# Mixture-of-experts stage: seven of seventeen 256-row tiles become 128-row tiles in whole fp32 products

## The diff under test

Expert counts are rounded up to 128 rows instead. Ten tiles keep 256 rows and the split products. Seven tiles have 128 rows, at the end of the slot space, for the experts with an odd number of 128-row units; they take fp32 weights straight from `raw` and fp32 rows and activations, one plain fp32 matmul per block, and nothing is split. The order of work sets each small tile between large ones (numbers from 10 on are small). `raw` of a small tile is free once its down-product is done. The loops over tiles are unrolled, and `ffn` computes slots and the expert of each tile for the two sizes. The core of the diff:

```diff
-TILES = (2 * N - NEXP) // TILE + NEXP
+UNITS = (2 * N - NEXP) // 128 + NEXP
+SMALLS = NEXP - 1
+BIGS = (UNITS - SMALLS) // 2
+TILES = BIGS + SMALLS
+SLOTS = BIGS * TILE + SMALLS * 128
+ORDER = (0, 1, 10, 2, 11, 3, 12, 4, 5, 13, 6, 14, 7, 15, 8, 9, 16)
...
@@ experts, sync: load @@
                 for f in range(FC):
-                    wait(sp, S["a_ready"], s * FC + f - FC + 1)
+                    if split(s - 1):
+                        sp.wait_ge(S["a_ready"], (s - 1) * FC + f + 1)
+                    elif has(s - 1):
...
@@ experts, scalar: body @@
                     act.wait_ge(S["h_ps"], n + 1)
-                    act.activation(gate[:, f % 2, :], ps_h[f % 4][:, 0, :], ACT.Silu,
+                    wait(act, S["a_ready"], n - 1)
+                    t = 128 * SIZE[s]
+                    act.activation(gate[:, f % 2, 0:t], ps_h[f % 4][:, 0, 0:t], ACT.Silu,
                                    bias=raw[f][:, 3 * D:3 * D + 1]).then_inc(S["gate_ready"], 1)
...
@@ experts, vector: body @@
+                    t = 128 * SIZE[s]
+                    product = act_f[:, f % 2, :] if LARGE[s] else a32[f % 4][:, :]
+                    dve.scalar_tensor_tensor(product, ps_h[f % 4][:, 1, 0:t], raw[f][:, 3 * D + 1:3 * D + 2],
+                                             gate[:, f % 2, 0:t], ALU.add, ALU.mult).then_inc(S["a_ready"], 1)
...
@@ experts, tensor: up and down @@
+                        if LARGE[s]:
+                            for i, x in ((HI, HI), (HI, LO), (LO, HI)):
+                                ins = pe.matmul(ps_h[f % 4][:, h, :], w1[f % 4][:, i, at], xT[LARGES[s] % U][:, x, c, :],
+                                                start=(c == 0 and i == x), stop=(c == 3 and i == LO))
+                        else:
+                            ins = pe.matmul(ps_h[f % 4][:, h, 0:128], raw[f][:, at], x32[LITTLE[s] % U][:, c, :],
+                                            start=(c == 0), stop=(c == 3))
...
+                else:
+                    pe.wait_ge(S["a_ready"], s * FC + f + 1)
+                    pe.matmul(ps_y[0][:, :], a32[f % 4][:, :], raw[f][:, 2 * D:3 * D],
+                              start=False, stop=last).then_inc(S["chunk_done"], 1)
```

More of the change, by code:

```diff
@@ L24 @@
 ACT = mybir.ActivationFunctionType
+AXIS = mybir.AxisListType
 N, D, E = 1250, 512, 40000
@@ L968, in route @@
         onesq = sb("onesq2", [NG, NG])
-        tile_no = sb("tile_no", [1, TILES])
-        tile_f = sb("tile_f", [1, TILES])
+        big_row = sb("big_row", [1, TILES + 1])
+        odd_row = sb("odd_row", [1, SMALLS])
+        reach = sb("reach", [1, TILES, NEXP - 1])
+        reach_odd = sb("reach_odd", [1, SMALLS, NEXP - 1])
+        by_pair = sb("by_pair", [1, TILES])
+        by_odd = sb("by_odd", [1, 4, SMALLS])
         s1 = [sb(f"s1_{k}", [NG, D]) for k in range(2)]
@@ L986, in route @@
         hit = sb("hit", [NG, NEXP, 2 * G])
+        odd = sb("odd", [NG, NEXP, 2 * G])
         rank = sb("rank2", [NG, NEXP, 2 * G])
-        small = sb("small2", [NG, 5, NEXP])
+        small = sb("small2", [NG, 9, NEXP])
         zeros = sb("zeros2", [NG, 2 * G])
-        zero_slots = sb("zero_slots", [128, TILE * D // 128])
-        cnt_i = sb("cnt_i2", [NG, 2, NEXP], I32)
+        zero_slots = sb("zero_slots", [128, 3 * D])
+        cnt_i = sb("cnt_i2", [NG, 3, NEXP], I32)
         pos = sb("pos2", [NG, 2 * G])
@@ L1023, in _ @@
             sp.wait_ge(S["zeros_set2"], 1)
-            slots = scratch["x_slots"].rearrange("(k p f) d -> k p (f d)", p=128, k=TILES)
-            for i in range(TILES):
+            slots = scratch["x_slots"].rearrange("(k p f) d -> k p (f d)", p=128, f=3)
+            for i in range(SLOTS // 384):
                 sp.dma_start(slots[i], zero_slots[:, :]).then_inc(S["filled2"], 16)
@@ L1034, in _ @@
             pool.memset(zeros[:, :], 0.0).then_inc(S["set2"], 1)
-            pool.iota(tile_no[:, :], [[TILE, TILES]], base=0, channel_multiplier=0,
+            pool.iota(big_row[:, 0:BIGS], [[TILE, BIGS]], base=0, channel_multiplier=0,
                       allow_small_or_imprecise_dtypes=True).then_inc(S["set2"], 1)
-            pool.wait_ge(S["set2"], 5)
+            pool.iota(big_row[:, BIGS:TILES + 1], [[TILE, (SMALLS + 1) // 2], [0, 2]], base=TILE * BIGS,
+                      channel_multiplier=0, allow_small_or_imprecise_dtypes=True).then_inc(S["set2"], 1)
+            pool.iota(odd_row[:, :], [[-128, SMALLS]], base=128 * (SMALLS - 1), channel_multiplier=0,
+                      allow_small_or_imprecise_dtypes=True).then_inc(S["set2"], 1)
+            pool.wait_ge(S["set2"], 7)
             pool.affine_select(out=tri[:, :], in_=onesq[:, :], compare_op=ALU.is_ge,
                                fill=0.0, base=-1, pattern=[[1, NG]], channel_multiplier=-1).then_inc(S["tri_set"], 1)
-            pool.wait_ge(S["filled2"], 16 * TILES)
+            pool.wait_ge(S["filled2"], 16 * (SLOTS // 384))
             pool.wait_ge(S["x3_done"], G)
@@ L1118, in _ @@
             link(dve.tensor_copy(choice[:, :, :], topi[:, :, 0:2].rearrange("p g i -> p i g")))
-            dve.wait_ge(S["set2"], 5)
+            dve.wait_ge(S["set2"], 7)
             chosen = choice[:, :, :].rearrange("p i g -> p (i g)")
@@ L1135, in _ @@
             dve.wait_ge(S["prefixed2"], 1)
[L1136 to L1146, removed]
+            link(dve.tensor_scalar(cnt_i[:, 0, :], ps_cnt[:, 1, :], 127.0, None, ALU.add))
@@ new lines, in _ @@
+            dve.tensor_scalar(cnt_i[:, 1, :], cnt_i[:, 0, :], TILE_BITS, TILE_BITS,
+                              ALU.logical_shift_right, ALU.logical_shift_left)
+            link(dve.tensor_scalar(cnt_i[:, 2, :], cnt_i[:, 0, :], 128, None, ALU.bitwise_and))
+            link(dve.tensor_copy(small[:, 1:3, :], cnt_i[:, 1:3, :]))
+            dve.tensor_tensor_scan(small[:, 3, :], small[:, 1, :], zeros[:, 0:NEXP], 0.0, ALU.add, ALU.add)
+            link(dve.tensor_tensor_scan(small[:, 4, :], small[:, 2, :], zeros[:, 0:NEXP], 0.0, ALU.add, ALU.add))
@@ new lines, in _, with by_expert @@
+            link(dve.tensor_tensor(small[:, 5:7, :], small[:, 3:5, :], small[:, 1:3, :], ALU.subtract))
+            dve.scalar_tensor_tensor(small[:, 7, :], ps_cnt[:, 0, :], -1.0, small[:, 5, :], ALU.add, ALU.add)
+            dve.scalar_tensor_tensor(small[:, 8, :], ps_cnt[:, 0, :], -1.0, small[:, 1, :], ALU.mult, ALU.add)
+            link(dve.tensor_tensor(small[:, 0, :], small[:, 3, :], small[:, 6, :], ALU.add))
+            def by_expert(k):
+                return small[:, k, :].unsqueeze(2).to_broadcast([NG, NEXP, 2 * G])
@@ new lines, in _ @@
+            dve.tensor_scalar(small[:, 0, :], small[:, 0, :], -1.0, float(SLOTS - 128), ALU.mult, ALU.add)
+            link(dve.tensor_tensor(odd[:, :, :], rank[:, :, :], by_expert(8), ALU.is_gt))
+            dve.tensor_tensor(odd[:, :, :], odd[:, :, :], by_expert(0), ALU.mult)
+            link(dve.tensor_tensor(rank[:, :, :], rank[:, :, :], by_expert(7), ALU.add))
+            link(dve.tensor_tensor(rank[:, :, :], rank[:, :, :], odd[:, :, :], ALU.add))
+            link(dve.tensor_tensor(rank[:, :, :], rank[:, :, :], hit[:, :, :], ALU.mult))
@@ L1151, in _, with reached @@
                             ).then_inc(S["slots_ready"], 1)
[L1152 to L1156, removed]
+            def reached(rows, k, n):
+                return (rows.unsqueeze(2).to_broadcast([1, n, NEXP - 1]),
+                        small[0:1, k, 1:NEXP].unsqueeze(1).to_broadcast([1, n, NEXP - 1]), ALU.is_ge)
+            dve.tensor_tensor(reach[:, :, :], *reached(big_row[:, 0:TILES], 5, TILES))
+            dve.tensor_tensor(reach_odd[:, :, :], *reached(odd_row[:, :], 6, SMALLS))
+            link(dve.tensor_scalar(by_odd[:, 1, :], odd_row[:, :], small[0:1, 4, NEXP - 1:NEXP], None, ALU.is_lt))
+            dve.tensor_reduce(by_pair[:, :], reach[:, :, :], AXIS.X, ALU.add)
+            link(dve.tensor_reduce(by_odd[:, 0, :], reach_odd[:, :, :], AXIS.X, ALU.add))
+            link(dve.tensor_tensor(by_odd[:, 2, :], by_odd[:, 0, :], by_pair[:, BIGS:TILES], ALU.subtract))
+            link(dve.tensor_tensor(by_odd[:, 3, :], by_odd[:, 2, :], by_odd[:, 1, :], ALU.mult))
+            link(dve.tensor_tensor(by_pair[:, BIGS:TILES], by_pair[:, BIGS:TILES], by_odd[:, 3, :], ALU.add))
+            link(dve.tensor_copy(plan["tile_expert"][:, :], by_pair[:, :]))
         @block.scalar
@@ L1164, in _ @@
             groups(act, linear)
-            act.wait_ge(S["set2"], 5)
+            act.wait_ge(S["set2"], 7)
             act.wait_ge(S["var2"], 1)
@@ L1197, in _ @@
             pe.wait_ge(S["params_in"], 16 * 5)
-            pe.wait_ge(S["set2"], 5)
+            pe.wait_ge(S["set2"], 7)
             groups(pe, linear)
@@ L1232, in experts @@
     FC = FF // 128
-    J = TILE // 128
     U = 2
-    ROUNDS = (TILES - 1) // U
     LAG = 2
@@ L1238, in experts @@
     HI, LO = 0, 1
+    LARGE = [k < BIGS for k in ORDER]
+    SIZE = [2 if large else 1 for large in LARGE]
```

(149 more changed lines are left out.)

## The program it belongs to

```python
def _L0_ffn_ref(x, router_w, router_b, fc1_w, fc1_b, fc2_w, fc2_b):   # x: (1, 1250, 512), 8 experts, h = 1024
    logits = jnp.einsum('btd,ed->bte', x, router_w) + router_b
    topk_val, topk_idx = jax.lax.top_k(logits, 2)
    weights = jax.nn.softmax(topk_val, axis=-1)
    onehot = jax.nn.one_hot(topk_idx, n_experts, dtype=x.dtype)
    cw = jnp.einsum('btk,btke->bte', weights, onehot)
    h = jnp.einsum('btd,efd->btef', x, fc1_w) + fc1_b
    h1, h2 = jnp.split(h, 2, axis=-1)
    a = jax.nn.silu(h1) * h2
    y = jnp.einsum('bteh,edh->bted', a, fc2_w) + fc2_b
    return jnp.einsum('bted,bte->btd', y, cw)
```

## The kernel as it stood

| | before |
|---|---|
| time, median of 3 runs (lowest to highest) | 2218.18 us (2217.57 to 2219.42) |
| profiled execution: its time, its span | 2219.74 us, 2218.0 us |
| busy share of the span: PE, PEld, DVE, ACT, POOL | 90%, 69%, 80%, 72%, 47% |
| HBM read, written | 284.00 MB, 29.99 MB |
| raw weights, DMA issues | 136 of 769.0 KB |
| expert stage, from its first load to the last store issued | 1547.23 to 2167.86 us |

### Profiler output for the unedited kernel

The page is one execution under the profiler, slowest core; times in us unless marked ns, Lnnn a source line. Parts: engine busy times, 40 slices in busy tenths (PEclk is TensorE's granted clock), DMA queues, the critical chain, the costliest instruction groups (busy, mean ns, idle before and its releaser), DMA issues. The chain is left out here.

```text
span 2218.0 us, 43345 instructions
## 1 busy us (share of the span) xinstructions
PE 1996.3 (90%) x11752; PEld 1535.3 (69%) x11752; DVE 1778.7 (80%) x4129; ACT 1597.7 (72%) x4331; POOL 1051.5 (47%) x1074
## 2 busy tenths in 40 slices
PE   2785899999999999999999999790999999999990
PEld 1564666666666666666666666580899999999990
DVE  8864799999999999999999999641666666666662
ACT  3985799999999999999999999320555555565550
POOL 0001888888888888888888887204000000000004
PEclk9877899999999999999999999755999999999995
DMA  2012545544454544455544544214756566665624
GB/s 70 17 33 65 161 152 157 156 153 151 153 158 156 154 154 151 155 157 156 152 151 154 158 155 151 106 59 120 279 190 215 200 209 205 207 202 205 214 96 148
DMA packets 128925, 337.56 MB, mean 152 GB/s; under 512 B 23212, under 2 KB 72681, under 8 KB 128729
## 3 DMA queue, kind: packets, MB, share of 16 engines
q0 software_dynamic: 46144, 169.09, 24.4%
q1 hardware_dynamic: 75159, 156.16, 21.2%
q10 hardware_dynamic: 7426, 10.08, 1.3%
HBM read 284.00 MB, written 29.99 MB: 142 GB/s over the span
## 5 line engine op out<-in xcount | busy, mean ns | idle before, releaser
L1458 PEld LDWEIGHTS ps_h<-xT,w 128*128 128x128 f32 x3264 | 408.8, 192 | 15.2 <-issue 4.0
L1458 PE MATMUL ps_h<-xT,w 128*128 128x256 f32 x3264 | 414.4, 284 | 4.1 <-DVE w L1397 4.1
L619 POOL DMA_INDIRECT rec<-in_rec,ids x332 | 345.5, 1041 | 101.2 <-DVE feat L739 94.5
L630 POOL DMA_INDIRECT rows<-node_rows,rec x332 | 321.6, 969 | 78.1 <-issue 77.5
L910 PE MATMUL ps_sum<-feat,oh 128*125 128x512 f32 x664 | 342.2, 597 | 5.7 <-DVE w L731 5.7
L639 POOL TENSOR_TENSOR v<-rows,w 128x384 f32<-128x384 f32 x332 | 327.8, 1013 | 32.2 <-DVE w L675 29.4
L1321 POOL DMA_INDIRECT acc<-y_slots,slot x20 | 25.1, 1256 | 638.8 <-ACTq L1239 633.0
L799 ACT ACTIVATE term<-rows,rec 128x128 f32<-128x128 f32 x996 | 323.6, 392 | 0.0
L739 DVE SCALAR_TENSOR_TENSOR feat<-feat,rec,v 128x128 f32<-128x128 f32 x996 | 287.3, 340 | 0.1
L1362 ACT ACTIVATE gate<-ps_h,raw 128x256 f32<-128x256 f32 x136 | 64.4, 474 | 251.5 <-PE ps_h L1458 251.5
L898 PE MATMUL ps_f<-w,z 64*128 64x512 f32 x664 | 242.0, 444 | 2.2 <-issue 1.9
(11 more groups left out here) (236 smaller groups left out, 4398.5 us busy)
## 6 DMA issues: line engine op xcount, KB each, us to landing
raw<-in_wc SPq DMA_DIRECT2D x136, 769.0 KB, 4.3
q0s<-tab SPq DMA_DIRECT2D x166, 125.0 KB
x_slots<-zero_slots SPq DMA_DIRECT2D x17, 512.0 KB, 6.0
xs_tile<-x_slots SPq DMA_DIRECT2D x17, 512.0 KB
y_slots<-y ACTq DMA_DIRECT2D x17, 512.0 KB, 3.2
rec<-in_rec,ids POOLq DMA_INDIRECT x332, 3.5
rows<-node_rows,rec POOLq DMA_INDIRECT x332, 4.5
x<-in_x SPq DMA_DIRECT2D x1, 2500.0 KB
```

The costliest lines, as they stand in the source:

```text
L619: pool.indirect_dma_start(out=rec[s % R][:, t, 0:REC], out_offset=None, in_=a["rec"], in_offset=bass.IndirectOffsetOnAxis(ap=keep["ids"][: ...
L630: pool.indirect_dma_start(out=rows[k][:, t, :], out_offset=None, in_=scratch["rows"], in_offset=bass.IndirectOffsetOnAxis(ap=rec[s % R][:, ...
L1458: ins = pe.matmul(ps_h[f % 4][:, h, :], w1[f % 4][:, i, at:at + 128], xT[k][:, x, c, :], start=(c == 0 and i == x), stop=(c == 3 and i == LO))
```

## A guess before measuring

The prediction took TensorE to bound the expert stage: seven small tiles at 22.7 us instead of 35.8 save 92 us, less 5 to 7 us for changes of kind, other terms about cancelling, giving 2131 us, range 2117 to 2152.

## On the chip

New time over old: 0.9571, so faster.

| | before | after |
|---|---|---|
| time, median (lowest to highest), us | 2218.17 (2217.57 to 2219.42) | 2123.43 (2122.36 to 2124.09) |
| ratio, 95% interval | | 0.9571 [0.9559, 0.9582] |
| span of the profiled execution, us | 2218.0 | 2121.1 |
| first bias load of the expert stage to its last store issued, us | 1547.23 to 2167.86 | 1547.92 to 2073.77 |

A forecast was written before the change was run, and what follows sets the result against it.

The forecast's parts named there:

- The price of a whole pass: Small expert tiles: 0.11 us per 128-column pass, from 125-column node products; chunk 2.7 us against 4.3, tile 22.7, seven save 92.
- The path: Expert stage: TensorE has no idle time to give back, so the 92 us saved by seven small tiles lie on the path.
- the reserve: Expert stage: raw buffers of a small tile come free late, losing about 1 us per change of kind, 5 to 7 in all.
- What a large and a small tile ask of the DMA engines: Expert stage: some 13.8 MB in 58.5 us, 236 GB/s, which should fit, as 208 took a DMA share of 0.61.
- The small terms: Longer slot arithmetic and unrolled code cost under 2 us; the shorter last tile gives back about as much.
- The way to a slower kernel: Small tiles: whole passes at clock 0.50, 0.21 us per 128 columns; tile about 43 us, kernel about 2269; chance of slower 0.04.

## Looking back

### Why the prediction was right

**The main cause.** The change made seven of seventeen tiles cheaper on the engine that sets the pace, TensorE: it is busy without a gap in the stage's steady part, before (120 of 120 us from 1660 to 1780 us) and after (431.8 of 431.8). TensorE's busy time in the expert stage fell from 612.60 to 517.75 us, 94.85 us or 13.55 us for each of the seven tiles, and the kernel fell by 94.7 us, from 2218.17 to 2123.43. A 256-row tile in split products (three passes a block on rounded parts, fp32r; a pass is one profiled record) took 35.8 us. A 128-row tile in whole fp32 products (two passes a block, nothing rounded) takes 35.8 - 13.55 = 22.25 us; with the seven put last, one behind another, a tile measured 22.2.

**Why it takes both halves.** The price of a block of the product, by its moving columns, from TensorE's rows at a granted clock of 1.00:

| moving columns | split: three fp32r passes | whole fp32: two passes |
|---|---|---|
| 128 | 3 x 0.109 = 0.33 us | 2 x 0.111 = 0.22 us |
| 256 | 3 x 0.119 = 0.36 us | 2 x 0.216 = 0.43 us |
| 512 | 3 x 0.233 = 0.70 us | 2 x 0.43 = 0.86 us |

From 128 to 512 columns a whole pass costs by its columns; a split pass at 128 columns is hardly cheaper than at 256. With the seven tiles cut to 128 rows but left in split products the kernel took 2165.48 us: the up-products stayed at 2.62 us a chunk (2.86 before), and only the down-products, whose columns are not the rows, were halved. With whole products on tiles of 256 rows it took 2269.49 us, 52.6 more than the kernel before beside it (2216.86). Together they give what neither does: half the rows bring 53.3 us, and on half the rows whole products bring a further 41 to 42.

What keeps a split pass of 128 columns at 0.109 us is not shown. By the Trainium skill, page "TensorE: Matmul & The Clock Gate", section "LDWEIGHTS (loading the stationary operand)", a weight load takes time by its columns; worked out from its formula, an estimate, that is 107 ns for 128. The spacing of the passes, 0.109 us, is near that; the records of the weight loads themselves last 192 ns on average and overlap. The busy share of the weight loads does not decide it: 25.4 of 27.0 us with the small tiles in split products, 111.0 of 120 in large tiles, and 90.2 of 90.85 us in whole up-products of 128 columns. No run changed the weight loads alone.

**The price of a whole pass** was taken from 125-column products in the node stage, 0.11 us at a granted clock of 1.00, and scaled by columns: 1.8 us for a small chunk's up-products and 0.9 for its down-product. Measured: 1.79 and 0.86. The tile was put at 22.7 us and the seven at a saving of 92; they measured 22.25 and 94.85. The scaling was right because a whole pass costs by its columns at these widths (0.111, 0.216 and 0.43 us). The Trainium skill, page "FP8 and Floating Point Precision", section "TensorE Precision Notes", counts four passes for true fp32; the trace shows two records a product, each of 0.43 us for 512 columns against 0.233 for an fp32r pass. A record takes nearly twice as long as such a pass; what it covers, no run shows. That a whole pass costs by its columns need not hold below 128 of them: in the router stage, at a granted clock of 0.50, whole passes of 8 columns take 0.20 us each (1481.49 to 1483.12) and transposes of 125 columns 0.22 (1480.61 to 1481.49):

```profile
1480.61 1.09 PE L1205 MATMUL ps_T<-ident,x3s 125*128 125x125 f32 x4
1481.49 1.70 PE L1214 MATMUL ps_l<-rw_s,x3Ts 128*125 128x8 f32 x8
1483.12 0.58 PE L1215 MATMUL ps_l<-rb_s,ones_row 1*125 1x8 f32 x2
```

**The path.** That TensorE had no idle time to give back, so that all of the saving would reach the end, was right: the stage is 94.8 us shorter for 94.85 us less work.

**What was mis-sized.** About 1 us was reserved for each change between kinds of tile, 5 to 7 us in all. (The order of work has thirteen such changes, so 1 us at each would make 13; 5 to 7 is about one for each small tile.) None of it came: from the first small tile on TensorE is busy for 431.8 of 431.8 us. That term, and the 2.9 us by which the saving was underestimated, are why the forecast of 2131 us lay 7.6 above the measurement; both errors lean the same way, so neither hid the other. Nearly all of the 2.9 us is the pass over 512 columns, put at 0.455 us and measured at 0.43, sixteen of them a tile. The fear behind the reserve, that buffers freed late would delay weights, does not hold even when all seven small tiles are put last: 2124.33 us, at 306 GB/s and no wait. What a large and a small tile ask of the DMA engines was summed a little low, as 13.8 MB and 236 GB/s: sixteen chunks of 769.0 KB (of 1024 bytes) and the rows in and out are 14.2 MB, 242 GB/s over 58.5 us, and 244 was measured from 1660 to 1780 us.

**The small terms.** Unrolling, allowed for with the slot arithmetic at under 2 us, showed no cost or gain: alone it took 2218.56 us against 2218.81. The slot arithmetic takes 0.7 us longer (9.83 instead of 9.12 from the last logits to the indices). The shorter last tile was expected to give back about as much as these two; behind its half-sized store the first gather starts 0.7 us sooner (2.28 us after the store instead of 3.00). So these terms cancel, at less than half of what was allowed. From the last store on, the end was 2.8 us shorter in the two profiled executions, but the 2.1 beyond that 0.7 are not shown to come from the change: with the loops unrolled alone, and the last store as before, the end took 47.9 us, against 50.1 before and 47.3 after.

**The way to a slower kernel** was whole passes at a granted clock of 0.50 (1.2 GHz), as in the router stage. Its price, 0.21 us for a pass of 128 columns, was a mean over a window in which most passes have 8 columns; the 0.22 of the transposes of 125 is the nearer row. It did not happen: TensorE runs from tile to tile without a gap, and the granted clock stayed at 1.00 (2.4 GHz) from the first small tile nearly to the stage's end.

### What to carry to other kernels

Which of two forms of an fp32 product is cheaper depends on the moving width: here three split passes win at 256 and 512 columns and two whole passes at 128, because a split pass hardly gets cheaper below 256 columns (0.109 us at 128, 0.119 at 256), while a whole pass is halved (0.111 and 0.216). Before tiles are made smaller, read from the trace what a pass costs at the smaller width; half the rows was not half the time in either form (28.2 us split, 22.25 us whole, of 35.8). Where one engine is busy for the whole stage and the others wait on it, its passes can be priced from another stage's rows of the same kind at the same granted clock; here that sum came to 92 us of the 94.85 measured.

### What was not expected of the hardware

The DMA engines kept TensorE fed at 306 GB/s over 130 us, at a share of 0.88, with the single set of eight buffers and with small tiles back to back; the kernel before moved 198 to 208 over windows of 110 to 120 us in this stage's steady part. And a whole fp32 pass over 128 columns (0.111 us) costs the same as a narrow fp32r pass (0.109 us), though over 512 columns it costs nearly twice as much (0.43 against 0.233): at that width the choice is only one of counting passes.
